# Layer-0 attention: three P.V groups per pair of units become two, and three convolution operations move

## What was changed

`values` now has two groups, of 12 and of 24 key tiles. The group of 24 stands in the even image behind the second group of transposes, directly ahead of the second score chunk; the group of 12 stands in the odd image between the third and the fourth score chunk. Scores and transposes around them are in a new order. The three convolution operations follow chunks (row 1, chunk 2), (row 3, chunk 0) and (row 7, chunk 0) in place of the last chunks of rows 2, 5 and 7.

```diff
-        TAP_ROWS = (2, 5, 7)
+        TAP_AFTER = ((1, 2), (3, 0), (7, 0))
-        V_TILES = 3 * COLS
-        V_GROUPS = 2 * TILES // V_TILES
+        V_TILES = [range(0, 3 * COLS), range(3 * COLS, 2 * TILES)]
+        V_GROUPS = len(V_TILES)
...
-                    chunk(ip, p, r, 0)
-                    if r:
-                        row_maximum(ip, r - 1)
-                    elif not start:
-                        row_maximum(ip - 1, ROWS - 1)
-                    for c in range(1, NCH):
+                    for c in range(NCH):
                         chunk(ip, p, r, c)
-                    if r in TAP_ROWS:
-                        conv_tap(ip, TAP_ROWS.index(r))
+                        if c == 0 and r:
+                            row_maximum(ip, r - 1)
+                        if c == 0 and not r and not start:
+                            row_maximum(ip - 1, ROWS - 1)
+                        if (r, c) in TAP_AFTER:
+                            conv_tap(ip, TAP_AFTER.index((r, c)))
...
-                for i in range(V_TILES * group, V_TILES * (group + 1)):
+                for i in V_TILES[group]:
...
                     transposes(ip, b, 1)
                     if b % 2 == 0:
                         behind(1)
-                    transposes(ip, b, 2)
-                    ahead(1)
-                    transposes(ip, b, 3)
-                    ahead(2)
-                    transposes(ip, b, 4)
-                    ahead(3)
-                    if b % 2:
+                        ahead(1)
+                        transposes(ip, b, 2)
+                        transposes(ip, b, 3)
+                        ahead(2)
+                        transposes(ip, b, 4)
+                        ahead(3)
+                    else:
+                        transposes(ip, b, 2)
+                        ahead(1)
+                        transposes(ip, b, 3)
+                        transposes(ip, b, 4)
+                        ahead(2)
                         values(ip, b // 2, 0)
+                        ahead(3)
                     transposes(ip, b, 5)
                     transposes(ip, b, 6)
                     ahead(4)
                     transposes(ip, b, 7)
-                    if b % 2 == 0:
-                        behind(2)
                     ahead(5)
                     transposes(ip, b, 8)
```

More of the change, by code:

```diff
@@ L714, in conv_tap @@
                 h = ip // HEAD_PAIRS
-                tap = (ip % HEAD_PAIRS) * len(TAP_ROWS) + k
+                tap = (ip % HEAD_PAIRS) * len(TAP_AFTER) + k
                 if k == 0:
```

## The program it belongs to

```python
v = x @ Wv + bv
lepe = lax.conv_general_dilated(v, dw_w, ..., feature_group_count=C) + dw_b     # B, H, W, C = 4, 48, 48, 128
...
attn = jnp.einsum('bhnd,bhmd->bhnm', qr, kr) + mask      # 8 heads, d = 16, N = 2304 tokens
out = jnp.einsum('bhnm,bhmd->bhnd', jax.nn.softmax(attn, axis=-1), vr)
...
out = out + lepe
return out @ Wo + bo
```

## The kernel as it stood

| what | value |
|---|---|
| time, median of 3 runs | 3836.81 us (3835.17 to 3839.79) |
| the profiled execution: its own time, its span | 3838.61 us, 3836.5 us |
| TensorE busy over the span | 93% |
| VectorE, ScalarE, GpSimd busy | 73%, 54%, 38% |
| from 1000 to 1040 us: TensorE, VectorE, ScalarE, GpSimd busy | 39.74, 31.51, 25.01, 19.76 us |
| granted TensorE clock in that stretch | 1.00 |
| mask-and-maximum operation of VectorE (L729), mean | 955 ns |

### One profiled run, no edit

One profiled execution on the slowest core, in us unless ns is written; L12 is line 12 of the kernel. 1 busy time (PEld: TensorE's weight loads), 2 busy tenths in 40 slices (PEclk: granted clock), 3 DMA queues, 4 the chain that ended last, 5 costly groups with the idle time before them and its releaser, 6 DMA issues. The chain is left out here.

```text
span 3836.5 us, 97899 instructions
## 1 busy us (share of the span) xinstructions
PE 3551.4 (93%) x30782; PEld 2678.6 (70%) x30782; DVE 2785.7 (73%) x6801; ACT 2080.6 (54%) x3661; POOL 1448.0 (38%) x671
## 2 busy tenths in 40 slices
PE   7759999999999999999999999999399999999776
PEld 4437777777777777777777777777277777778555
DVE  6858777777777777877777777778465555644598
ACT  3336666666666666666666666666145454545433
POOL 2335555555555555555555555555100000000223
PEclk8879999999999999999999999999699999999788
DMA  5444224223224223322422422221520111000001
GB/s 168 140 116 105 80 90 123 89 84 106 88 87 126 88 67 101 110 86 95 110 74 95 118 89 88 70 87 60 158 79 14 40 54 40 1 1 0 28 13 38
DMA packets 122409, 307.36 MB, mean 80 GB/s; under 512 B 15609, under 2 KB 85292, under 8 KB 101548
## 3 DMA queue, kind: packets, MB, share of 16 engines
q1 hardware_dynamic: 122284, 305.78, 25.8%
HBM read 251.43 MB, written 54.31 MB: 80 GB/s over the span
## 5 line engine op out<-in xcount | busy, mean ns | idle before, releaser
L729 DVE CUSTOM_DVE_ANT_0 c_S<-c_Sps,mask_tiles 128x768 f32<-128x768 f32 x1728 | 1607.5, 955 | 531.8 <-PE c_Sps L781 521.1
L670 ACT ACTIVATE c_PT<-c_Tps 128x512 f32<-128x512 f32 x2592 | 1457.6, 602 | 927.4 <-PE c_Tps L792 861.4
L642 POOL TENSOR_SCALAR c_S<-c_S,c_row_max 128x2304 f32<-128x2304 f32 x576 | 1264.4, 2195 | 1195.6 <-DVE c_row_max L740 1195.6
L792 PE MATMUL c_Tps<-ident,c_S 128*128 128x128 f32 x10368 | 1457.8, 274 | 4.1 <-ACT c_PT L670 4.1
L792 PEld LDWEIGHTS c_Tps<-ident,c_S 128*128 128x128 f32 x10368 | 1219.7, 140 | 261.1 <-issue 119.1
L781 PE MATMUL c_Sps<-c_K,c_Q 96*128 (+1 forms) x3456 | 853.6, 328 | 59.2 <-DMA c_Q<-q_parts 40.9
L805 PE MATMUL c_Ops<-c_PT,c_V 128*32 128x256 f32 x10368 | 648.8, 383 | 0.8 <-ACT c_PT L670 0.8
L781 PEld LDWEIGHTS c_Sps<-c_K,c_Q 96*128 96x128 bf16 x3456 | 325.5, 98 | 209.5 <-issue 136.0
L805 PEld LDWEIGHTS c_Ops<-c_PT,c_V 128*32 128x32 f32 x10368 | 304.6, 109 | 222.4 <-ACT c_PT L670 46.4
L1242 DVE TENSOR_SCALAR_CACHE_REDUCE l_S<-l_Sps 128x384 f32<-128x384 f32 x432 | 240.5, 558 | 270.7 <-PE l_Sps L1089 242.7
L1019 ACT ACTIVATE l_PT<-l_Tps 128x384 f32<-128x384 f32 x432 | 196.5, 491 | 395.2 <-PE l_Tps L1110 395.2
(11 more groups left out here) (209 smaller groups left out, 1914.6 us busy)
## 6 DMA issues: line engine op xcount, KB each, us to landing
mask_tiles<-in_mask SPq DMA_DIRECT2D x144, 1152.0 KB, 7.7
numerators<-c_O SPq DMA_DIRECT2D x288, 64.0 KB
l_num<-numerators SPq DMA_DIRECT2D x8, 2304.0 KB, 8.5
q_parts<-f_parts SPq DMA_DIRECT2D x12, 576.0 KB, 3.4
k_parts<-f_parts SPq DMA_DIRECT2D x12, 576.0 KB
c_Q<-q_parts SPq DMA_DIRECT2D x72, 96.0 KB
c_K<-k_parts SPq DMA_DIRECT2D x8, 864.0 KB, 8.6
c_vpad<-v_padded SPq DMA_DIRECT2D x8, 756.0 KB, 15.0
```

The lines of the kernel that those rows point to most:

```text
L642: pool.tensor_scalar(S[:, slot, :], S[:, slot, :], -1.0, row_max[:, slot:slot + 1], ALU.mult, ALU.add).then_inc(shifted, 1)
L670: act.activation(dst, src, ACT.Exp, scale=-1.0).then_inc(exp_done, 1)
L729: dve.tensor_tensor_reduce(out=S[:, r % ROW_SLOTS, cols(CH, c)].rearrange("p (k n) -> p k n", k=2), in0=Sps[:, n % S_SLOTS, :, 0:GW], in1= ...
L792: last = pe.transpose(Tps[:, g % T_SLOTS, cols(P, k)], S[:, (2 * b + t) % ROW_SLOTS, cols(P, kt)], ident[:, :])
```

## Timing with the edit

Faster: a run takes 2.1% less time than it did.

The changed kernel takes 3757.10 us (median of 6 runs, 3753.13 to 3759.81) where the kernel before, in 6 runs beside it, takes 3838.91 us: a ratio of 0.9786 (95% interval 0.9774 to 0.9799), or 82 us less. The profiled execution's span is 3754.9 us.

A forecast was written before the change was run, and what follows sets the result against it. TensorE's fixed order bounds the layer-0 core: 0.64 us saved a stretch, less 0.25 for ScalarE and 0.1 for the convolution, net 0.3, 144 times, 43 us; with more if ScalarE keeps up, 3788 us, between 3750 and 3815.

The forecast's parts named there:

- Two waits of 0.22 us for the slot of the fourth chunk: TensorE, layer-0 core: the new order keeps chunks sharing a PSUM slot 1.97 us apart, saving 0.44 us a stretch.
- The edges of the P.V groups: TensorE: one P.V group fewer, and chunks rather than transposes behind the other two, spare about 0.2 us a stretch.
- ScalarE gives 0.25 us back: After the 24-tile group, ScalarE and TensorE both need 7.8 us; transposes wait 0.25 us on ScalarE behind the copy.
- The convolution operation beside the group of 12 tiles: VectorE, behind (row 1, chunk 2): delays a later chunk 0.2 us a pair, 0.1 a stretch; the other two cost nothing.
- The way to end slower: VectorE and ScalarE, starved nearly 3 us, cause 0.8 us waits a stretch: 3860 us; chance of slower 0.05.

## Afterwards

### Why the prediction was right, and where its sizes were not

The gain comes from TensorE's fixed order in the layer-0 attention, where a stretch of two images (two stretches make a pair) took 17.01 us and takes 16.18 us in one stretch of a pair and 16.5 to 16.7 in the other. The larger part is the new order of score chunks and transposes, which ended a wait for a PSUM slot in each image: with the new order but three P.V groups the kernel took 3791.2 us, with the joined group but the old order 3807.4, with both 3757.1, against 3838.9 before; the convolutions were moved in all three. The forecast was 3788 us, a gain of 49 us where 82 were measured. The direction and the main mechanism held, one step failed (a wait on ScalarE that isn't there), and two more terms of the sum were too small.

**Two waits of 0.22 us for the slot of the fourth chunk go, 0.44 a stretch.** Right. In the new order no chunk follows the one before last so soon, and the four transposes ahead of the fourth chunk of an image, or their like, cost 0.44 us where they cost 0.65, and 0.70 once in every second stretch; the two waits of a stretch come to 0.43 and 0.48 us by turns. That it was the slot shows on VectorE, whose mask operation on the chunk two before the fourth ends at 1006.59 us, 0.15 ahead of the fourth chunk's start at 1006.74:

```profile
1005.63 0.96 DVE L729 CUSTOM_DVE_ANT_0 c_S<-c_Sps,mask_tiles 128x768 f32<-128x768 f32 x1 [0.52 <-PE c_Sps L781]
```

With the joined group in the old order the four transposes ahead of a fourth chunk still cost 0.65 us or more.

**The edges of the P.V groups spare 0.2 us.** An edge is the time that a P.V group adds to its neighbours' plain cost. The term was too small: the groups spare 0.40 us in the stretch from 1011.87 to 1028.05, and 0.37 on average over the stage's trace. In the kernel before, around one group:

```profile
1013.75 0.60 PE L792 MATMUL c_Tps<-ident,c_S 128*128 128x128 f32 x4
1014.40 0.50 PE L781 MATMUL c_Sps<-c_K,c_Q 96*128 x2
1014.88 1.50 PE L805 MATMUL c_Ops<-c_PT,c_V 128*32 128x256 f32 x24
1016.32 1.09 PE L792 MATMUL c_Tps<-ident,c_S 128*128 128x128 f32 x8
1017.25 0.49 PE L781 MATMUL c_Sps<-c_K,c_Q 96*128 x2
```

The chunk ahead of the group costs 0.48 us and not 0.33, the eight transposes behind it 0.93 and not 0.88. One group fewer saves an edge of 0.10 to 0.15 us ahead of it. Score chunks behind the groups save 0.06 and 0.05 where transposes stood. Together these are the 0.2 us of the prediction, or a little more. The rest, 0.13, it had not named at all: 24 tiles in one group hold TensorE for 2.73 us, two groups of 12 for 2.86. It had also counted a group at its duration of 1.50 us, where the next start comes after 1.43, so it took the edges for nearly 0.4 us where they were 0.45 in the stretch that it read. The join was worth 37 us in the old order (3807.4 against 3844.4, convolutions moved in both) and 34 in the new one (3757.1 against 3791.2). The Trainium skill says on the page "TensorEngine Tiling (Array Packing)", section "Key Properties", that changing the tiling mode drains TensorE. The P.V matmuls here use 32 columns of the array each and the transposes 128; the edges of 0.10 us ahead of each group would fit that, while no run here shows that a drain is what they are.

**ScalarE gives 0.25 us back, as twelve exponentials of 0.602 us and a copy fill TensorE's 7.8 us.** This step failed: in the steady stretches no transpose waits for ScalarE. The prediction took an operation's duration for its spacing. Operations of 0.60 us that stand in a row start 0.48 to 0.49 us apart: in the changed kernel, after the output copy, five exponentials take 2.56 us from first start to last end:

```profile
1019.51 0.60 ACT L670 ACTIVATE c_PT<-c_Tps 128x512 f32<-128x512 f32 x1 [0.17 <-PE c_Tps L791]
1020.01 0.59 ACT L678 ACTIVATE c_O<-c_Ops 128x512 f32 x1
1020.48 2.56 ACT L670 ACTIVATE c_PT<-c_Tps 128x512 f32<-128x512 f32 x5
```

(2.56 - 0.60) / 4 = 0.49, so the thirteen operations need 6.4 us and not 7.8.

On the page "ScalarE: Activation LUTs", section "What ACT_TABLE_LOAD costs", the Trainium skill says that ScalarE's operations in a row overlap by about 93 ns; the traces here have 0.11 to 0.12 us, and the sum above goes by them.

The suspicion itself was a near miss: with a second output copy in each stretch the kernel took 3821.3 us, 0.45 us a stretch for 0.48 us of work. The transposes started 0.35 us later for it, so the changed kernel had 0.13 us of room behind the copy. At the change of a head, where ScalarE also places a half of V (0.58 us to the next start), the changed kernel does wait:

```profile
543.45 0.49 PE L780 MATMUL c_Sps<-c_K,c_Q 96*128 x2
544.21 1.14 PE L791 MATMUL c_Tps<-ident,c_S 128*128 128x128 f32 x8 [0.27 <-ACT c_PT L670]
```

0.76 us in place of 0.33. Such waits lengthen two pairs at each of the seven changes of head by about 0.5 us, where the kernel before had one pair like that; this takes some 4 us from the gain.

**The convolution operation beside the group of 12 tiles costs 0.1 us a stretch, the other two vanish under the 24 tiles.** Right on which operation costs and which do not; the size is 0.18 (0.36 once a pair, ahead of the sixth chunk of an odd image). The operation starts 1.13 us after the start of the mask operation ahead of it. With the convolutions at their old places, the operation in the same place of the other stretch started 0.89 us after it and delayed its chunk by only 0.12, so the late start accounts for the difference of 0.24. It is the first of its pair's three operations, and in the traces before and after it is the first that starts late wherever it stands, mostly by 0.99 us before and 1.12 after, where 0.88 is plain. In the code the first waits for one more semaphore than the other two; no run tried it without. With that operation shrunk to eight elements in a partition, the other two in place, the kernel took 3725.0 us, 32 less, and no steady chunk waited for VectorE: the other two cost nothing. That the three moved is what makes the rest pay: with the new order and the joined group but the convolutions at their old places it took 3821.2 us, one chunk in each pair waiting 1.22 us. Moved alone, in the old order, they gained nothing (3844.4 against 3838.8).

**The sum.** For a stretch, on average: 0.45 from the slot waits, 0.37 from the P.V groups, -0.18 for the convolution and -0.03 for slower transposes behind a delayed chunk (eight of them take 0.99 us and not 0.88 in every second pair), 0.61. Over 144 stretches that is 88 us, less 4 at the changes of head, 84; the stage became 83.7 us shorter. The forecast had 0.44 + 0.2 - 0.25 - 0.1, 0.29. That is 43 us or 3794; the stated 3788 took another 6 us off in case ScalarE kept up, which the sum did not derive.

**The way to end slower**, that VectorE and ScalarE can't catch up after nearly 3 us without work, did not happen with the convolutions where the change put them. With them at the old places (3821.2 us), or with 0.48 us more on ScalarE (3821.3), about four fifths of the gain were gone.

### What to carry to other kernels

When one engine's fixed order bounds a loop, write down the start-to-start distance that each two-slot buffer needs (here 1.74 us) and order the work so that each pair of users keeps it; fill long stretches of the bounding engine with the optional work of the others, and move that work in the same step, since either alone may bring a fraction or nothing (18 and -6 of 82 us here). Size an engine's capacity by the spacing of its operations in a row, not by their durations; a row with a copy or a burst behind a stall shows it.

### What the runs showed of the hardware beyond what was expected

- A P.V group of 12 tiles holds TensorE for 1.43 us and one of 24 for 2.73: the second dozen costs 1.30. A group costs another 0.10 to 0.15 us at its start, and 0.05 to 0.06 us when transposes rather than scores follow.
- ScalarE's operations on 128x512 elements last 0.60 us and start 0.48 to 0.49 us apart; the transposes that need the slot of one start 0.67 us after its start.
- Eight transposes that start late behind a wait for ScalarE or behind a delayed chunk mostly took 0.98 to 1.02 us and not 0.88. Why was not tried.
- GpSimd's subtraction of the row maximum took 2195 ns on average before and 2450 ns after, for the same work, and the places of the convolutions are the cause: the five further kernels that have them at the new places, with the old order or the new and with two groups or three, show 2449 to 2452, and the changed kernel with them put back 2192. It matters which operation starts first. In the changed kernel 144 of the 576 subtractions start while a convolution operation runs on VectorE, and these take 3.2 us where the others take 2.2. In the kernel before no subtraction starts so; there 73 convolution operations start while a subtraction runs, and 66 of them take 1.6 to 1.7 us where the others take 1.4. One of each, after and before:

```profile
1012.60 1.41 DVE L722 SCALAR_TENSOR_TENSOR c_conv<-c_vpad,taps,c_conv  x1
1012.85 3.21 POOL L642 TENSOR_SCALAR c_S<-c_S,c_row_max 128x2304 f32<-128x2304 f32 x1 [0.76 <-DVE c_row_max L740]
```

```profile
1013.29 2.19 POOL L642 TENSOR_SCALAR c_S<-c_S,c_row_max 128x2304 f32<-128x2304 f32 x1 [2.51 <-DVE c_row_max L740]
1015.05 1.63 DVE L722 SCALAR_TENSOR_TENSOR c_conv<-c_vpad,taps,c_conv  x1
```

In the layer-0 core no engine's wait for GpSimd shows in either trace, so the longer subtractions cost nothing here.
